# Causal mask of a fused attention and feed-forward kernel: from mask products on TensorE to a minimum on VectorE

### What does this kernel compute?

```python
# x: (32, 2048, 1024) f32, 16 heads of 64
x = x + layernorm(attn(layernorm(x), w_qkv, w_proj))
x = x + layernorm(ffn(layernorm(x), w_router, W1, b1, W2, b2))

# attn: q, k, v = split(x @ w_qkv)
att = einsum('bhqd,bhkd->bhqk', q, k) / sqrt(64)
att = softmax(where(tril, att, -inf))          # causal
out = einsum('bhqk,bhkd->bhqd', att, v) @ w_proj

# ffn (mixture of depths): the top 1024 of 2048 tokens by hidden @ w_router
h = gelu(selected @ W1 + b1)                   # F = 4096
output = hidden.at[top_idx].add(sigmoid(top_scores) * (h @ W2 + b2))
```

### What does the change do?

The mask is no longer added to the scores. Every score product now ends its own accumulation, and its semaphore is raised for each key tile at once. Behind the exponentials of a diagonal double step VectorE takes, for both key tiles, the minimum of the 128 columns on the diagonal of both heads (one instruction of 128x256) and a tile that holds 3e38 where the key may be seen and 0 where it may not. The products of such a step wait for these minima. In VectorE's order they stand at the place of the products, that is behind all work of the slot.

```diff
+MASKED = {}
+for _d, (_r, _qc, _hp, _m) in enumerate(DS):
+    if _m >= 2 * _qc:
+        MASKED[_d] = 2 * len(MASKED)
...
-        maskT = sb("maskT", [128, 128], BF16)
+        maskT = sb("maskT", [128, 256], BF16)
...
             def scores(d):
...
-                            start=True, stop=not dg, tile_position=(hh * 64, 0))
-                    if not diag:
-                        mm.then_inc(sem["t_sc"], 1)
-                if diag:
-                    for s, kt, n0, dg in geometry(d):
-                        for hh in range(2):
-                            mm = e.matmul(out=PS[s % 2][:, hh * 512 + n0:hh * 512 + n0 + 128],
-                                          lhsT=maskT, rhs=ident_b, start=False, stop=True)
-                        mm.then_inc(sem["t_sc"], 1)
+                            start=True, stop=True, tile_position=(hh * 64, 0))
+                    mm.then_inc(sem["t_sc"], 1)

             def products(d):
...
-                e.wait_ge(sem["a_ex"], 2 * d + 2)
+                if d in MASKED:
+                    e.wait_ge(sem["v_mk"], MASKED[d] + 2)
+                else:
+                    e.wait_ge(sem["a_ex"], 2 * d + 2)
...
-            e.tensor_scalar(out=maskT, in0=iota, scalar1=iotac, scalar2=NEG,
-                            op0=ALU.is_gt, op1=ALU.mult)
+            for hh in range(2):
+                e.tensor_scalar(out=maskT[:, hh * 128:(hh + 1) * 128], in0=iota, scalar1=iotac, scalar2=BIG,
+                                op0=ALU.is_ge, op1=ALU.mult)
...
             for it in PLAN:                      # VectorE
                 kind = it[0]
-                if kind == "N":
+                if kind == "PV":
+                    if it[1] in MASKED:
+                        for s, kt, n0, dg in geometry(it[1]):
+                            tri = attb[s % 4].rearrange("p (h q) -> p h q", h=2)[:, :, n0:n0 + 128]
+                            e.wait_ge(sem["a_ex"], s + 1)
+                            e.tensor_tensor(out=tri, in0=tri, in1=maskT.rearrange("p (h q) -> p h q", h=2),
+                                            op=ALU.min).then_inc(sem["v_mk"], 1)
+                elif kind == "N":
```

More of the change, by code:

```diff
@@ L25 @@
 NHP = H // 2
-NEG = -30000.0
+BIG = 3.0e38
 NB = 5
@@ L371 @@
 a_cw a_ex a_nl a_nm a_ov a_tw a_fo
-v_c v_cc v_pc v_ao v_ov v_hp v_bs v_ag v_mr v_x2 v_sc v_h2 v_s2 v_rk v_rr v_ri v_wc v_wd v_ca v_z v_fc v_nc v_b
+v_c v_mk v_cc v_pc v_ao v_ov v_hp v_bs v_ag v_mr v_x2 v_sc v_h2 v_s2 v_rk v_rr v_ri v_wc v_wd v_ca v_z v_fc v_nc v_b
 g_io g_ln g_rs
@@ L529, in scores @@
                     e.wait_ge(sem[f"d_q{g % 2}"], 16 * (g // 2 + 1))
-                diag = geometry(d)[0][3]
                 for s, kt, n0, dg in geometry(d):
```

### What did one profiled run look like?

One profiled execution on the slowest core, in us unless ns is written; L12 is line 12 of the kernel. 1 busy time (PEld: TensorE's weight loads), 2 busy tenths in 40 slices (PEclk: granted clock), 3 DMA queues, 4 the chain that ended last, 5 costly groups with the idle time before them and its releaser, 6 DMA issues.

```text
span 3639.8 us, 58001 instructions; the slowest of 8 cores (3609.9 to 3639.8 us)
## 1 busy us (share of the span) xinstructions
PE 2939.4 (81%) x17637; PEld 1256.0 (35%) x17926; DVE 1475.3 (41%) x2607; ACT 1783.9 (49%) x2194; POOL 907.1 (25%) x1448
## 2 busy tenths in 40 slices
PE   5999988887899899988899899966688877658760
PEld 2444333333343343333343343332333323223330
DVE  3445553437522222337533333337333133533217
ACT  3125777764445545545455555645456586021302
POOL 1243322223300111113322321213222121232214
PEclk9999999999999999989999999988899999869885
DMA  7456877645544454535565665623465534548646
GB/s 245 153 173 211 250 226 232 221 134 178 164 146 136 153 149 143 176 101 188 167 213 179 192 202 168 191 92 107 151 195 191 182 128 138 199 124 247 211 115 198
DMA packets 279223, 634.12 MB, mean 174 GB/s; under 512 B 33448, under 2 KB 91920, under 8 KB 278416
## 3 DMA queue, kind: packets, MB, share of 16 engines
q1 hardware_dynamic: 194768, 348.75, 31.8%
q0 software_dynamic: 84160, 281.65, 22.9%
HBM read 466.13 MB, written 164.13 MB: 173 GB/s over the span
## 4 chain that ended last, share of the span: by engine, by line
PE 55%; issue 11%; DMA 11%; ACT 11%; DVE 8%; POOL 3%; DVEq 0%; ACTq 0%; POOLq 0%; another core or an unknown queue 0%; SPq 0%
PE OV L671 11%; PE OV L631 9%; PE OV L661 9%; ACT attb L986 8%; PE PV L561 5%; PE PS L535 5%; PE OV L616 5%; PE OV L641 5%; PE SU L567 4%; DVE st L692 2%; DMA u_d<-usb 2%; PE PS L545 2%; DMA x2f<-x_d 1%; DMA usb<-h_d,idc 1%; DMA y<-x2f 1%
## 5 line engine op out<-in xcount | busy, mean ns | idle before, releaser
L986 ACT ACTIVATE attb<-PS,cpool 128x1024 bf16<-128x1024 f32 (+3 forms) x1280 | 1183.3, 981 | 771.0 <-PE PS L545 416.1
L535 PE MATMUL PS<-qt,stage 64*128 64x512 bf16 (+3 forms) x2560 | 399.0, 356 | 176.1 <-ACT attb L986 172.6
L561 PE MATMUL PV<-attb,stage 128*64 128x512 bf16 (+3 forms) x2560 | 470.2, 368 | 75.4 <-DVE pvs L754 64.8
L661 PE MATMUL OV<-g_sel,stage 128*128 128x512 bf16 x2002 | 461.1, 389 | 54.6 <-ACT zg L1025 39.9
L671 PE MATMUL OV<-zg,stage 128*128 128x512 bf16 x1993 | 448.9, 383 | 34.0 <-DMA stage<-w_t 13.0
L567 PE MATMUL SU<-attb,ones 128*64 128x512 bf16 (+3 forms) x2560 | 448.0, 357 | 0.0
L661 PEld LDWEIGHTS OV<-g_sel,stage 128*128 128x128 bf16 x2048 | 201.7, 100 | 308.0 <-issue 85.1
L1025 ACT ACTIVATE zg<-OV,b1c 128x512 bf16<-128x512 f32 x256 | 174.9, 686 | 262.4 <-PE OV L661 262.1
L671 PEld LDWEIGHTS OV<-zg,stage 128*128 128x128 bf16 x2048 | 198.8, 99 | 273.9 <-issue 47.6
L561 PEld LDWEIGHTS PV<-attb,stage 128*64 128x64 bf16 x2560 | 147.4, 110 | 358.5 <-issue 299.4
L616 PE MATMUL OV<-wv,h1T 128*128 128x512 bf16 x977 | 243.7, 397 | 31.0 <-ACT usb L1034 14.9
(11 more groups left out here) (140 smaller groups left out, 3201.2 us busy)
## 6 DMA issues: line engine op xcount, KB each, us to landing
stage<-w_t SPq DMA_DIRECT2D x512, 256.0 KB
xr<-x POOLq DMA_DIRECT2D x64, 512.0 KB
x_d<-xr POOLq DMA_DIRECT2D x64, 512.0 KB
stage<-wqk_t SPq DMA_DIRECT2D x128, 256.0 KB
xin<-x POOLq DMA_DIRECT2D x48, 512.0 KB
x2f<-x_d POOLq DMA_DIRECT2D x48, 512.0 KB, 5.0
y<-x2f POOLq DMA_DIRECT2D x48, 512.0 KB, 4.2
v_d<-vst POOLq DMA_DIRECT2D x32, 512.0 KB
```

What stands on the lines that cost most here:

```text
L535: mm = e.matmul(out=PS[s % 2][:, hh * 512 + n0:(hh + 1) * 512], lhsT=kt_[g % 2][hh * 64:hh * 64 + 64, kt * 128:(kt + 1) * 128], rhs=qt[g % ...
L561: e.matmul(out=PV[hh * 64:(hh + 1) * 64, n0:512], lhsT=vt_[g % 2][:, kt * 128 + hh * 64:kt * 128 + hh * 64 + 64], rhs=attb[s % 4][:, hh * ...
L661: mm = e.matmul(out=ov, lhsT=wt[:, ci * 128:(ci + 1) * 128], rhs=selT[:, ci * 512:(ci + 1) * 512], start=(ci == 0), stop=(ci == NC - 1))
L986: e.activation(out=attb[s % 4].rearrange("p (h q) -> p h q", h=2)[:, :, n0:512], in_=PS[s % 2].rearrange("p (h q) -> p h q", h=2)[:, :, n0 ...
```

### How long did it take before?

| | |
|---|---|
| time, median of 3 runs | 3653.81 us (3643.35 to 3689.7) |
| profiled execution, its time | 3641.37 us |
| its span, slowest core | 3639.8 us (cores: 3609.9 to 3639.8) |
| TensorE matmul busy | 2939.4 us, 81% of the span |
| ScalarE busy | 1783.9 us, 49% |
| VectorE busy | 1475.3 us, 41% |
| GpSimd busy | 907.1 us, 25% |
| mean granted TensorE clock | 0.936 of full speed |
| chain that ended last | PE 55%, issue 11%, DMA 11%, ACT 11%, DVE 8%, POOL 3% |

### What was predicted before the run?

TensorE's fixed order was taken to set the pace in attention, with products now behind VectorE's queue: 230 + 50 - 105 (mask products) - 105 (absorbed) = +70 us, plus about 10 for VectorE's waits, gives 3,735 us, between 3,600 and 3,850.

### Faster or slower?

The kernel now needs 4.7% more time.

The changed kernel takes 1.0473 of the time before, 95% interval 1.0414 to 1.0532, with times of 3817 to 3830 us.

A forecast was written before the change was run, and what follows sets the result against it.

The forecast's parts named there:

- Step 1: Products of the 256 diagonal double steps wait for VectorE's minima: 1.8 us in about half (230 us), 0.4 us elsewhere (50 us).
- The forecast's 10 us for such earlier work of VectorE: Waits of VectorE that now reach TensorE through the minima: about 10 us added.
- Step 2: On TensorE in diagonal double steps, 1,024 mask products go: 105 us saved, about 0.4 us per step, nearly all on the path.
- Step 3: While TensorE stands, the next step's exponentials go on and its scores no longer wait: about 105 us absorbed over 128 steps.
- Step 4: VectorE's total of 1,475 us grows by about 215 us at most, which is no limit by itself.
- The way to the other side: Slots' last units are emptied by ScalarE or early, so minima finish early: 105 us kept almost whole, about 3,560 us.

### Why was the prediction wrong, though its direction was right?

The forecast was slower by over 2% with a chance of 0.53, and a time of 3,735 us, 81 us above the median of 3,653.81 us before. Measured were 4.73%, some 172 us. The mechanism was named; the sum was about half of what came.

**The main cause: a place in VectorE's queue.** The products of a diagonal step wait for two minima that stand behind all of VectorE's work of the slot. TensorE stood 332.7 us for them on core 4 (the numbers of this section are of that core where no other is named). With only this wait added to the kernel before, through a one-column memset in the same place, and every mask product kept, the kernel was 4.76% slower. With only the minima added, and no wait of TensorE, it was 0.7% slower. With the changed kernel's minima moved ahead of the slot's work the fastest time fell from 3817 us to 3630 us. The same instructions of some 284 ns are nearly free in one place and cost some 5% in another.

**Step 1, the stall (+280 us forecast, 332.7 measured): right in kind, 16% short.** The forecast took 1.8 us for 128 steps and 0.4 us for the rest. In the one step from which the 1.8 us were read the stall came out at 1.41 us, less than 1.8, since a minimum took 284 ns and not 420 ns. But 160 steps stalled and the mean was 2.08 us, by a long tail: 20 stalls of 4 us and more make 115 us, nine of them behind the ranking of the tokens, whose instructions last up to 2.35 us, and others behind layer-norm statistics. The forecast's 10 us for such earlier work of VectorE was too small.

**Step 2, the removed mask products (105 us forecast, 26 measured as TensorE's busy time): this is the step that failed.** The forecast counted the 105.0 us of the mask products' records as time that TensorE gains. Two things were wrong with this term.

First, the records of matmuls overlap those of their neighbours. With the mask products left out and nothing in their place, core 3 kept its clock (0.936 before, 0.935 then) and its busy time fell by 67.3 us and not by 105. About 38 us of the term were never there to gain.

Second, the forecast had no term for the clock. In the changed kernel the granted clock of core 4 fell over the span from 0.935 to 0.921, and in chunk 0 of the second sequence from 0.95 to 0.86. Counted over the trace, TensorE was busy 215.0 us at the lower of its two levels (1.2 GHz in place of 2.4) before and 303.5 us after. Half of the 88.5 us more, 44 us, is an estimate of what this cost, and with the 26.0 us that were left it makes 70, near the 67.3 of the core that kept its clock. After a stall of 6.45 us, for one, a pair of products took 0.64 us in place of 0.41, at a granted clock of 0.50. The Trainium skill's page "TensorE: Matmul & The Clock Gate", Part 1, says that the clock is set by how busy the engine has been recently. The trace agrees in chunk 0 of the second sequence, where TensorE's idle time grew from 11.1 to 32.4 us as the clock fell.

The stalls lower the clock, and on some cores the missing products do so too. With only the wait added and every mask product kept, the busy time of cores 4, 5 and 7 rose by 34.7 to 49.6 us. With the mask products left out and no wait, it fell on these cores by 44.9 to 49.1 us and not by 67, at clocks 0.008 to 0.010 lower than before. That removal alone made the kernel 1.36% faster, 50 us.

**Step 3, what is absorbed (105 us forecast, 99 measured): right in size by luck, only one third of it by the way that was named.** The scores' wait for the exponentials fell by 36.0 us (169.5 to 133.5). The other 63.1 us is the products' wait for VectorE's copy of the last group's sums (66.5 to 3.4), which stood there before and now falls within the wait for the minima (3.4 us are left of it).

The account of core 4: +332.7 (minima) - 99.1 (absorbed) - 37.0 (all other idle time of TensorE, a remainder that the forecast did not have and the runs do not explain) - 26.0 (busy time) = +170.6 us, the growth of the span.

**Step 4, VectorE's total is no limit: right.** It went from 1475.1 to 1589.4 us, 42% of the span. The time of one minimum was overestimated by drawing a line from f32 instructions: 0.42 us against 284 ns. The Trainium skill's page "VectorE: DVE Perf Modes", in the section on the perf-mode tier table, puts `tensor_tensor` on bf16 in SBUF at 2x. With the formula (N + 151) / 0.96 that its section on the TRN2 errata gives for f32 `tensor_tensor`, and half the columns for 2x, that is an estimate of (128 + 151) / 0.96 = 291 ns, and the trace agrees within 7 ns. The shorter minimum would have changed the forecast's sum by some 35 us (128 steps, two minima of 0.14 us less), in the wrong direction for this result.

**The way to the other side**, minima that finish early so that all 105 us are kept (3,560 us), can't be had even in the better place: there the kernel took 3630 us, since the saving itself is worth some 50 us and 104.5 us of waits for the minima stayed.

Left open: why the clock falls on some cores when only the products are missing, and how this and the stalls add up. On cores 4, 5 and 7 the wait alone made +41.3 us of busy time at the mean and the removal alone -46.7, together -5.4; the changed kernel, which has both, measured -19.2.

### What carries over to other kernels?

When work moves to another engine, ask not how busy that engine is but what stands ahead of the new instruction in its queue, and whether the receiver needs the result before or after that: read one step of the timeline, and then look for the longest things that can ever stand there. Put such an instruction where its input has just become ready (here: ahead of the slot, not behind it). And do not take the busy time of a group of matmuls for what its removal saves: read on the timeline how much sooner the next instruction begins, and compare the granted clock. Here 105.0 us of records were 67.3 us of TensorE's time on a core that kept its clock, 50 us of the kernel's time, and 26.0 us of TensorE's time beside the stalls.

### What was not expected of the hardware?

The records of four small matmuls in a row, 0.41 us together at the mean, were worth 0.25 us of TensorE's way at the mean, since they overlap the records on either side. And the granted clock of one stage says little by itself: with the mask products left out, chunk 0 of the third sequence went from 0.92 to 0.82 on core 4 (62.75 us of busy time for 435 matmuls, then 65.03 for 370) and from 0.87 to 0.93 on core 3 (64.14 us, then 57.23). Last, late exponentials had a part in only 10 of the 160 waits for the minima (3.5 us in all), though VectorE itself waited 113 us for exponentials just before its minima: those waits fell while TensorE was still busy with the slot's units.
